# Mamba, norm sums and experts of a convolution, state-space and attention network on one core: two states per VectorE product, small sums on ScalarE, centring as one product, second layer in two PSUM banks

### What does this kernel compute?

```python
x = L0_conv(x)                                   # quantised depthwise + pointwise convolution
# second stage: x + mamba(_gn(x))
def _gn(v, G=32, eps=1e-05):                     # groups of two channels
    g = v.reshape(B_, G, C_ // G, H_, W_)
    m = jnp.mean(g, axis=(2, 3, 4), keepdims=True)
    s = jnp.var(g, axis=(2, 3, 4), keepdims=True)
    return ((g - m) / jnp.sqrt(s + eps)).reshape(v.shape)
# Mamba: 128 inner channels, 16 states, scan over the 3136 tokens of an image
delta = softplus(dt @ dt_proj_w.T + dt_proj_b)
deltaA = jnp.exp(einsum('bld,dn->bldn', delta, A))
deltaBu = einsum('bld,bln,bld->bldn', delta, Bm, u)
state = dA * state + dBu ; y = einsum('bdn,bn->bd', state, c_t)
...
# last stage: t + experts(_ln_t(t)), _ln_t = layer norm over the 64 channels of a token
logits = xf @ gate_w + gate_b                    # 8 experts, softmax, the two best weigh
for w1, bb1, w2, bb2, we in experts:             # 64 -> 128 -> 64
    h = gelu(xf @ w1 + bb1)
    acc = acc + we[:, None] * (h @ w2 + bb2)
```

### Which lines change?

In Mamba the four PSUM banks for B become one tensor, and for an even state J whose neighbour J+1 is not a state of GpSimd (7 or 15) VectorE multiplies both banks in one instruction of 896 columns, with delta times u read twice; the states 6 and 14 keep a single product. The product of J+1 so stands ahead of the scan of J-1. The small sums of the group norm (mean square, variance, bias of the normalisation) go from VectorE to ScalarE, the division by the number of pixels goes into ScalarE's copy of the group sums, and the offsets of the steps move. In the experts a chunk is centred by one product of 448 columns with the 128 by 128 matrix into one bank, where four products of 64 by 64 on halves of 224 columns went into two banks; the order of the rows of the variances follows. The bank that this frees becomes a second one for the second layer, whose products now wait for the weighting of two steps before.

```diff
@@ -929,7 +929,7 @@
     SQUARE_AT = [28, 44, 47, 48, 52, 53, 54]
-    MOMENTS_AT, GROUP_AT, VAR_AT, RSTD_AT, BIAS_AT, NORM_AT, CLEAR_AT = 60, 66, 68, 70, 72, (80, 84), 86
+    MOMENTS_AT, GROUP_AT, VAR_AT, RSTD_AT, NORM_AT, CLEAR_AT = 60, 64, 66, 68, (80, 84), 86
     FIRST = LEVELS_AT[0] - T
...
@@ -964,11 +963,11 @@
         sums, mom, junk = sb("sums", [P, 2, NCH]), sb("mom", [C, 2]), sb("junk", [C, CH])
-        gv, rs = sb("gv", [P, 5]), sb("rs", [P, 2])
+        gv, rs = sb("gv", [P, 7]), sb("rs", [P, 2])
         pJ = [ctx.enter_context(nc.psum_tensor(f"mb_pJ{i}", [P, 512], F32)) for i in range(3)]
...
         pY = ctx.enter_context(nc.psum_tensor("mb_pY", [P, 512], F32))
-        pB = [ctx.enter_context(nc.psum_tensor(f"mb_pB{i}", [P, 512], F32)) for i in range(NDB)]
+        pB = ctx.enter_context(nc.psum_tensor("mb_pB", [P, NDB, 512], F32))
         block = ctx.enter_context(nc.Block())
@@ -1081,11 +1080,25 @@
+            def take_moments(b):
+                after(a, norm_r, 2 * b)
+                a.wait_ge(g_ps, b + 1)
+                a.activation(gv[:, 0:2], pC[:, 0:2], ACT.Identity, scale=1.0 / HW).then_inc(var_s, 1)
+
             def rstd(b):
-                a.wait_ge(g_r, b + 1)
-                a.activation(rs[:, 0:1], gv[:, 2:3], ACT.Ln).then_inc(rs_l, 1)
+                if b == 0:
+                    a.wait_ge(pad_r, 3)
+                a.wait_ge(var_s, 4 * b + 1)
+                a.activation(gv[:, 3:4], gv[:, 0:1], ACT.Square).then_inc(var_s, 1)
+                a.activation(gv[:, 5:6], gv[:, 0:1], ACT.Identity, scale=-1.0).then_inc(var_s, 1)
+                a.wait_ge(var_s, 4 * b + 3)
+                a.activation(gv[:, 2:3], gv[:, 3:4], ACT.Relu, bias=gv[:, 1:2], scale=-1.0).then_inc(var_s, 1)
+                a.wait_ge(var_s, 4 * b + 4)
+                a.activation(rs[:, 0:1], gv[:, 2:3], ACT.Ln, bias=gv[:, 6:7]).then_inc(rs_l, 1)
                 a.wait_ge(rs_l, b + 1)
                 a.activation(rs[:, 1:2], rs[:, 0:1], ACT.Exp, scale=-0.5).then_inc(rs_r, 1)
+                a.wait_ge(rs_r, b + 1)
+                a.activation(gv[:, 4:5], rs[:, 1:2], ACT.Identity, scale=gv[:, 5:6]).then_inc(nb_r, 1)
...
@@ -1192,6 +1205,9 @@
                         square(b, c)
+                b = image_at(J, VAR_AT)
+                if b is not None:
+                    take_moments(b)
                 b = image_at(J, RSTD_AT)
@@ -1206,24 +1222,7 @@
                 after(v, g_ps, b)
-                v.tensor_reduce(mom[:, :], sums[0:C, :, :], AX, ALU.add).then_inc(mean_s, 1)
-                v.wait_ge(mean_s, b + 1)
-                v.tensor_scalar(mom[:, :], mom[:, :], 1.0 / HW, None, ALU.mult).then_inc(e_r, 1)
-
-            def variance(b):
-                v.wait_ge(g_ps, b + 1)
-                v.tensor_copy(gv[:, 0:2], pC[:, 0:2]).then_inc(var_s, 1)
-                v.wait_ge(var_s, 3 * b + 1)
-                v.tensor_tensor(gv[:, 3:4], gv[:, 0:1], gv[:, 0:1], ALU.mult).then_inc(var_s, 1)
-                v.wait_ge(var_s, 3 * b + 2)
-                v.tensor_tensor(gv[:, 2:3], gv[:, 1:2], gv[:, 3:4], ALU.subtract).then_inc(var_s, 1)
-                v.wait_ge(var_s, 3 * b + 3)
-                v.tensor_scalar(gv[:, 2:3], gv[:, 2:3], 0.0, 1e-5, ALU.max, ALU.add).then_inc(g_r, 1)
-
-            def norm_bias(b):
-                after(v, norm_r, 2 * b)
-                v.wait_ge(rs_r, b + 1)
-                v.scalar_tensor_tensor(gv[:, 4:5], gv[:, 0:1], -1.0, rs[:, 1:2], ALU.mult, ALU.mult).then_inc(nb_r, 1)
+                v.tensor_reduce(mom[:, :], sums[0:C, :, :], AX, ALU.add).then_inc(e_r, 1)
@@ -1250,13 +1249,19 @@
                     v.wait_ge(du_r, g + 1)
-                v.wait_ge(b_r, spread(J) + 1)
-                wide = pB[J % NDB][:, 0:CH]
-                v.tensor_tensor(wide, wide, du[:, g % 2, :], ALU.mult).then_inc(dbu_r, 1)
+                if is_own(J + 1):
+                    v.wait_ge(b_r, spread(J) + 1)
+                    wide = pB[:, J % NDB, 0:CH]
+                    v.tensor_tensor(wide, wide, du[:, g % 2, :], ALU.mult).then_inc(dbu_r, 1)
+                else:
+                    v.wait_ge(b_r, spread(J) + 2)
+                    wide = pB[:, J % NDB:J % NDB + 2, 0:CH]
+                    v.tensor_tensor(wide, wide, du[:, g % 2, :].unsqueeze(1).to_broadcast([P, 2, CH]), ALU.mult)\
+                        .then_inc(dbu_r, 2)
...
                 g, n = J // N_ST, J % N_ST
-                wide = pB[J % NDB][:, 0:CH]
+                wide = pB[:, J % NDB, 0:CH]
                 if is_own(J):
@@ -1279,8 +1284,9 @@
             v.memset(xn[:, 0:2], 0.0).then_inc(pad_r, 1)
+            v.memset(gv[:, 6:7], 1e-5).then_inc(pad_r, 1)
             for J in range(FIRST, TT + N_ST):
-                if 0 <= J < TT and not is_own(J):
+                if 0 <= J < TT and J % 2 == 0:
                     input_term(J)
@@ -1299,12 +1305,6 @@
                     moments(b)
-                b = image_at(J, VAR_AT)
-                if b is not None:
-                    variance(b)
-                b = image_at(J, BIAS_AT)
-                if b is not None:
-                    norm_bias(b)
                 b = image_at(J, CLEAR_AT)
...
@@ -1366,7 +1366,7 @@
                 after(pe, scan_r, J - NDB + 1)
-                pe.matmul(pB[J % NDB][:, 0:CH], S.sel_bc[:, n - sum(m < n for m in OWN), :], bc[:, g % 2, :], start=True,
+                pe.matmul(pB[:, J % NDB, 0:CH], S.sel_bc[:, n - sum(m < n for m in OWN), :], bc[:, g % 2, :], start=True,
                           stop=True).then_inc(b_r, 1)
@@ -2402,10 +2402,10 @@
         pick, rsc = sb("pick", [P, NCH, 32]), sb("rstd_rows", [2 * 32, 2, HALF])
-        sq, hid, y = sb("sq", [P, 2, 2, HALF]), sb("hid", [P, 2, 2, CH]), sb("y", [P, 2, CH])
+        sq, hid, y = sb("sq", [P, 2, CH]), sb("hid", [P, 2, 2, CH]), sb("y", [P, 2, CH])
         pH = [[ctx.enter_context(nc.psum_tensor(f"me_pH{s}{i}", [P, 512], F32)) for i in range(2)] for s in range(2)]
-        pN = ctx.enter_context(nc.psum_tensor("me_pN", [P, 2, 512], F32))
-        pY, pL = (ctx.enter_context(nc.psum_tensor(f"me_{n}", [P, 512], F32)) for n in ("pY", "pL"))
+        pN, pL = (ctx.enter_context(nc.psum_tensor(f"me_{n}", [P, 512], F32)) for n in ("pN", "pL"))
+        pY = [ctx.enter_context(nc.psum_tensor(f"me_pY{i}", [P, 512], F32)) for i in range(2)]
@@ -2438,9 +2438,9 @@
                 sp.wait_ge(rs_r, 2 * u + 2)
-                for img in range(2):
-                    sp.dma_start(rs_rows[u % 2, img].rearrange("(r n) -> r n", n=HALF),
-                                 rsc[32 * img:32 * img + 2 * NCH, 1, :]).then_inc(rs_out, 16)
+                for half in range(2):
+                    sp.dma_start(rs_rows[u % 2].rearrange("i (c h n) -> h c i n", h=2, n=HALF)[half],
+                                 rsc[32 * half:32 * half + 2 * NCH, 1, :]).then_inc(rs_out, 16)
                 sp.wait_ge(rs_out, 32 * u + 32)
@@ -2480,12 +2480,7 @@
                 after(pe, sq_r, NCH * u + c)
-                for half in range(2):
-                    o = CH * c + HALF * half
-                    for img in range(2):
-                        mm = pe.matmul(pN[rows(half), img, 0:HALF], S.cent_m[rows(img), rows(img)],
-                                       t3[rows(img), u % 2, o:o + HALF], start=True, stop=True)
-                mm.then_inc(centred, 1)
+                pe.matmul(pN[:, 0:CH], S.cent_m[:, :], t3[:, u % 2, cols(c)], start=True, stop=True).then_inc(centred, 1)
@@ -2493,9 +2488,9 @@
                 pe.wait_ge(sq_r, NCH * u + c + 1)
-                for img in range(2):
-                    mm = pe.matmul(pL[32 * img:32 * img + 32, 0:HALF], pick[:, c, :], sq[:, c % 2, img, :], start=(c == 0),
-                                   stop=(c == NCH - 1))
+                for half in range(2):
+                    mm = pe.matmul(pL[32 * half:32 * half + 32, 0:HALF], pick[:, c, :],
+                                   sq[:, c % 2, HALF * half:HALF * half + HALF], start=(c == 0), stop=(c == NCH - 1))
                 mm.then_inc(var_ps, 1)
@@ -2542,10 +2537,10 @@
                 e, J = s % N_EXP, NE * t + s
-                after(pe, y_r, J)
+                after(pe, y_r, J - 1)
                 pe.wait_ge(hid_r, 2 * J + 2)
                 for img in range(2):
-                    mm = pe.matmul(pY[rows(img), 0:CH], S.mw2[:, e, :], hid[:, s % 2, img, :], start=True, stop=True)
+                    mm = pe.matmul(pY[s % 2][rows(img), 0:CH], S.mw2[:, e, :], hid[:, s % 2, img, :], start=True, stop=True)
                 mm.then_inc(y_ps, 1)
@@ -2568,7 +2563,7 @@
                 a.wait_ge(centred, NCH * u + c + 1)
-                a.activation(sq[:, c % 2, :, :], pN[:, :, 0:HALF], ACT.Square).then_inc(sq_r, 1)
+                a.activation(sq[:, c % 2, :], pN[:, 0:CH], ACT.Square).then_inc(sq_r, 1)
@@ -2688,7 +2683,7 @@
                     v.wait_ge(y_ps, J + 1)
```

(11 more changed lines are left out.)

### What did one profiled run look like?

The page is one execution under the profiler, slowest core; times in us unless marked ns, Lnnn a source line. Parts: engine busy times, 40 slices in busy tenths (PEclk is TensorE's granted clock), DMA queues, the critical chain, the costliest instruction groups (busy, mean ns, idle before and its releaser), DMA issues. The chain is left out here.

```text
span 11700.5 us, 149046 instructions
## 1 busy us (share of the span) xinstructions
PE 9832.0 (84%) x43519; PEld 4067.0 (35%) x43519; DVE 8689.6 (74%) x12058; ACT 7160.5 (61%) x12501; POOL 7371.8 (63%) x6572
## 2 busy tenths in 40 slices
PE   2647888888888888888888889959988869889989
PEld 1313333333333333333333345533344432222222
DVE  7878999999999999999999965562244434444444
ACT  0276776767677676767767657734555545555555
POOL 2407888888888888888888865522222225455545
PEclk9868999999999999999999999979988879999999
DMA  4444545555454555555455432216411115555555
GB/s 147 194 191 160 177 172 176 173 177 176 175 176 172 176 174 177 176 174 175 172 176 178 167 106 95 93 56 211 154 50 51 45 55 134 140 133 143 137 136 128
DMA packets 305354, 1719.62 MB, mean 147 GB/s; under 512 B 44753, under 2 KB 109854, under 8 KB 253214
## 3 DMA queue, kind: packets, MB, share of 16 engines
q1 hardware_dynamic: 300180, 1709.17, 45.5%
q10 hardware_dynamic: 4394, 1.13, 0.0%
HBM read 1467.29 MB, written 217.16 MB: 144 GB/s over the span
## 5 line engine op out<-in xcount | busy, mean ns | idle before, releaser
L1450 POOL TENSOR_TENSOR mb_hC<-mb_state,mb_C 128x448 f32<-128x448 f32 x3584 | 4020.3, 1134 | 731.3 <-DVE mb_state L1271 710.1
L1378 PE MATMUL mb_pY<-mb_hC,ident 128*128 128x448 f32 x7168 | 3245.9, 539 | 0.5 <-POOL mb_hC L1450 0.4
L1271 DVE TENSOR_TENSOR_SCAN mb_state<-mb_dA,mb_state,mb_pB 128x448 f32<-128x448 f32 x2688 | 3028.5, 1131 | 1.0
L1154 ACT ACTIVATE mb_dA<-mb_delta,Aneg 128x448 f32<-128x448 f32 x3136 | 1971.0, 657 | 489.2 <-DVE mb_delta L1246 434.7
L1255 DVE TENSOR_TENSOR mb_pB<-mb_pB,mb_du 128x448 f32<-128x448 f32 x3136 | 1900.2, 606 | 0.6 <-PE mb_pB L1369 0.4
L2702 POOL TENSOR_TENSOR me_t<-me_t,me_y 128x448 f32<-128x448 f32 x896 | 1050.9, 1173 | 1113.0 <-DVE me_y L2691 1113.0
L1369 PE MATMUL mb_pB<-mb_bc,sel_bc 96*128 96x448 bf16 x3136 | 1108.7, 354 | 666.6 <-DVE mb_state L1271 662.7
L2594 ACT ACTIVATE me_hid<-me_pH,moe_b 128x448 f32<-128x448 f32 x1792 | 1032.7, 630 | 902.4 <-PE me_pH L2539 902.0
L1378 PEld LDWEIGHTS mb_pY<-mb_hC,ident 128*128 128x128 f32 x7168 | 1365.4, 191 | 342.2 <-issue 243.4
L2691 DVE SCALAR_TENSOR_TENSOR me_y<-me_pY,moe_b,me_cwide 128x448 f32<-128x448 f32 x896 | 611.2, 682 | 1118.9 <-PE me_pY L2548 1079.2
L1369 PEld LDWEIGHTS mb_pB<-mb_bc,sel_bc 96*128 96x128 bf16 x3136 | 300.5, 96 | 2362.5 <-issue 2221.8
(11 more groups left out here) (503 smaller groups left out, 15577.5 us busy)
## 6 DMA issues: line engine op xcount, KB each, us to landing
mb_C<-mamba_c SPq DMA_DIRECT2D x896, 896.0 KB, 4.4
me_cwide<-expert_weights SPq DMA_DIRECT2D x224, 896.0 KB, 10.3
mb_B<-mamba_c SPq DMA_DIRECT2D x224, 448.0 KB, 4.3
xe_x<-in_x_dram SPq DMA_DIRECT2D x16, 1568.0 KB, 6.5
dw_x<-in_x_dram SPq DMA_DIRECT2D x16, 1568.0 KB, 9.1
h_conv<-dw_h SPq DMA_DIRECT2D x16, 1568.0 KB, 6.1
hs_h<-h_conv SPq DMA_DIRECT2D x16, 1568.0 KB, 8.3
h_pointwise<-pw_h SPq DMA_DIRECT2D x16, 1568.0 KB, 5.1
```

The costliest lines, as they stand in the source:

```text
L1154: a.activation(dA[:, k % NDA, :], delta[:, g % 2, :], ACT.Exp, scale=S.Aneg[:, n:n + 1]).then_inc(exp_r, 1)
L1271: v.tensor_tensor_scan(h[:, n, :], *terms, h[:, n, CH - 1:CH] if g % NCH > 0 else 0.0, ALU.mult, ALU.add)\
L1378: pe.matmul(pY[:, 0:CH], S.ident[:, :], prod[:, J % NPR, :], start=False, stop=(n == N_ST - 1)).then_inc(y_r, 1)
L1450: g_eng.tensor_tensor(prod[:, J % NPR, :], h[:, n, :], cs[:, n, :], ALU.mult).then_inc(prod_r, 1)
```

### How fast was the old version?

| | before |
|---|---|
| median of 3 runs | 11703.47 us (11700.35 to 11703.53) |
| the profiled execution | 11702.27 us, span 11700.5 us, mean granted clock 0.957 |
| busy over the span | PE 84%, DVE 74%, ACT 61%, POOL 63% |
| 800 to 6800 us (Mamba): busy of 6000 us | PE 5215, DVE 5925, ACT 4175, POOL 5142 |
| 9100 to 11690 us (end of window attention, experts): busy of 2590 us | PE 2253, DVE 1118, ACT 1440, POOL 1164 |
| state sum, `mb_pY` L1378, on PE | 7168 records of 539 ns |
| scan, `mb_state` L1271, on DVE | 1131 ns each |
| B product, `mb_pB` L1255, on DVE | 3136 of 606 ns |
| weighting `me_y` L2691, on DVE | 896 of 682 ns |

### What was expected?

VectorE was taken to set the pace in Mamba, busy 5925 of 6000 us. Small sums, pair product, late B and experts summed as 11703 - 60 - 75 + 25 - 4 = about 11590 us, range 11530 to 11680.

### What happened to the run time?

About level: a run takes 0.34% more time than it did.

| | before | after |
|---|---|---|
| median | 11700.35 us (7 runs, 11695.67 to 11703.53) | 11736.9 us (7 runs, 11728.7 to 11751.74) |
| ratio | | 1.0034, 95% interval 1.0024 to 1.0043 |
| span of the profiled execution, mean granted clock | 11700.5 us, 0.957 | 11742.4 us, 0.948 |
| Mamba, first to last scan or product of a state | 939.8 to 6873.4, 5933.6 us | 937.6 to 6845.3, 5907.7 us |
| experts, first first-layer product to last GELU | 9618.7 to 11693.2, 2074.5 us | 9590.3 to 11735.4, 2145.1 us |

What follows compares the result with a forecast made beforehand.

Steps and rivals of the forecast that it cites:

- The small sums: Mamba's group norm: operations leaving VectorE total about 2.5 us per image, 80 us over 32 images; 60 us taken as saved.
- I give back 25 us: Mamba's pair product: loss allowed for TensorE delivering the second B late where it has three extra products in a step.
- Net about nothing: Experts: 45 us recovered by the second bank against 41 us more for centring; entered as 4 us saved.
- The pair product: Mamba on VectorE: 1344 merged products each save 0.055 us of fixed cost, 75 us, before 25 us given back.
- counter-case: Mamba: late second B stalls VectorE 0.15 us or more at 1344 pairs, 200 us, near 11760 us; slower overall given 0.06.
- 41 us forecast: Experts on TensorE: centring by one product over 448 columns doubles streaming, about 0.37 us more for each of 112 chunks.
- the 45 us that the second bank was to recover: Experts: part of TensorE's 108.7 us wait for the weighted sum; the rest, waiting for normalised tokens, comes back.

### Why was the prediction wrong?

**The outcome and its main cause.** 11590 us was forecast and 11736.9 us measured. Two parts of the change are losses, and they outweigh the one gain. The moved small sums alone took 86 us off (11611.75 against 11698.06 us). Mamba's pair product alone added 53 us (11757.23 against 11703.91 us). The centring as one product, with its strided store, alone added 77 us (11780.88 us), the larger of the two losses. The second bank of the second layer came to about nothing net: the experts took 2145.1 us with it and 2144.3 us without. The sum, 44 us, is near the 37 us measured for the whole. In the times of the two stages the four are -80, +51, +70 and +1 us, 42 us, against 45 us measured. Two steps of the prediction failed: "I give back 25 us" for the late second B, and "Net about nothing" for the experts.

**The small sums: right, and mis-sized low.** The prediction added up 2.5 us of small operations per image, 80 us, and took 60, in the belief that some of the durations of 1030 and 796 ns were waiting that would return. The Mamba stage became 80 us shorter (5933.6 to 5853.2 us). The durations were indeed mostly waiting: in 31 of 32 images these operations ended within 0.03 us of the end of a GpSimd instruction, and in the first image, without one, they took 0.16 us. But VectorE was busy 99% of this part, so the waiting went with the operations and did not return, and ScalarE took them without making VectorE wait (its idle time in the stage fell from 8 to 3 us).

**The pair product: the gain near, the wait mis-sized.** The prediction took 0.055 us saved per merged product, 75 us; with the pairs alone all products together held VectorE 60 us less, 0.044 us for each of 1344, and 0.049 us with five pairs a chunk. The Trainium skill, in "Vector Engine (DVE) Microarchitecture Reference", section "Measured stream behaviour on trn2", gives about 75 ns of fixed cost per instruction; the estimate by it is 1344 times 75 ns, 101 us, so here the page's figure is high by half or more, and the measurement decides. The step that failed is "I give back 25 us": VectorE waited 87 us for B with the pairs alone, and 97 us in the whole change. The prediction did say that TensorE would be late where it has extra products. It did not place them among the 16 steps of a chunk: three products of the projections at step 5, one more at steps 6 and 8, and two state sums at step 7, behind which TensorE comes too late mainly for the pair of states 10 and 11, by about 0.4 us in 170 of 224 chunks. With these two states kept single, VectorE's waits for B fell to 10.8 us, and the kernel took 11675.31 us, 23 us less than the kernel before it, where all six pairs had cost 53 us. The prediction's counter-case, a late B at each of 1344 pairs, gave 11760 us; that the whole change came near it is luck, as the lateness was larger and at one pair in seven, and more than half of the losses lay in the experts.

**The experts, "net about nothing": wrong.** The cost of the centring was well seen, 41 us forecast and 46 us read from the distance of two variance products, 4.76 and 5.16 us. The four products of 64 by 64 ran in the four quadrants at once over 224 columns; the one product streams 448 columns through an array of which half the weights are zeros. The Trainium skill's "TensorEngine Tiling (Array Packing)", section "Key Properties", says that tiles operate independently and can execute in parallel; the trace agrees, with 0.54 us for eight records.

What failed is the 45 us that the second bank was to recover, and two things that the prediction put at nothing.
- The recovered wait. TensorE's wait for the weighting fell from 108.7 to 40.4 us. But its idle time in the stage fell only from 214 to 210 us: the tokens for the gates come no sooner, so TensorE ran ahead into another wait. Some 4 us were recovered, not 45.
- The strided store. The new order of the variance rows makes the destination of the store strided, and SyncE took 0.80 us to issue each of the two, where it took 0.36 us. The normalised tokens of the next pair wait for it. With the contiguous store put back the experts took 2115.0 us in place of 2145.1 us. The prediction didn't price the row order at all.
- The clock. With two banks the wait of 3 to 4 us stands right in front of the gate products. In one pair, at 10216.47 to 10226.71 us of the trace, the granted clock was 1.2 GHz from before that wait until past the gates: 3.21 us for fourteen records that take 1.70 us at 2.4 GHz. They took 3.07 us or more in 14 of the 16 pairs. TensorE's busy time at half clock in the experts went from 81 to 158 us, of which half, 39 us, is the most that it can have cost. With the old wait put back in four steps of a pair this time was 117 us, the idle time 193 us, and the experts 37 us shorter, with one wait more in the program.

**What stays open.** The stage's busy time grew by 75 us, less than the 46 us of streaming and the 39 us at half clock together, so the clock's share is nearer 30 us; that is an estimate from these figures. How much of the centring's 70 us in this stage belongs to the streaming and how much to the store is not split by a run: 46 us by distance and 30 us by the store make 76 us, but the second was measured beside the second bank. The second bank with the old centring wasn't tried: the eight banks are full. Nor were the small sums on ScalarE together with five pairs a chunk, the two that gained alone. That the small operations wait for GpSimd rests on the times of their ends, not on a run.

### What carries over to other kernels?

Merging two instructions of the pacing engine also merges their deadlines: lay out the producer's load step by step and leave single the pair behind its busiest steps, here one of six, which turned a loss of 53 us into a gain of 23. Block-diagonal weights that run as concurrent quadrants were cheaper here than one full product although they are more instructions (0.54 against 0.95 us a chunk); trade them away only where TensorE has idle time. A buffer that lets an engine run ahead to a fixed arrival only moves its wait (here 214 us of idling became 210), and on TensorE the place of the wait decided which products ran at half clock.

### What was unexpected of the hardware?

- An added semaphore wait shortened a stage by 37 us (2145.1 to 2108.4 us), since it moved TensorE's idling away from the gate products and left 17 us less of idling and 41 us less of work at half clock.
- SyncE's issue time of a store from 14 partitions grew from 0.36 to 0.80 us when only the order of its destination rows changed; as it stands in a chain of dependences, this cost 30 us over 16 pairs.
- VectorE operations on one or two columns, recorded with 1030 and 796 ns, ended with GpSimd's instruction of the moment, and took 0.16 us where GpSimd stood still. About six such operations per image, 2.5 us by their records, were worth 80 us of the Mamba stage over 32 images.
